# Scores of the first attention from two exact float32r parts per factor, two heads in the two row halves of TensorE, three banks in each ring

### What does this kernel compute?

```python
x = L0_attn_x                                     # 8 x 512 x 128
x = x + attn0(layernorm(x), Wq, bq, Wk, bk, ...)  # the part that is changed
x = x + ffn0(layernorm(x), ...)                   # top 2 of 8 experts, with a capacity
x = x + attn1(layernorm(x), ...)                  # causal, 16 heads of 64
x = x + ffn1(layernorm(x), ...)                   # top 4 of 8 experts

def attn0(x, ...):
    q, k, v = heads(x @ Wq.T + bq), heads(x @ Wk.T + bk), heads(x @ Wv.T + bv)   # 16 heads of 8
    a = softmax(einsum('bhnd,bhmd->bhnm', q, k) * 8 ** -0.5, axis=-1)
    o = einsum('bhnm,bhmd->bhnd', a, v)           # then x1 - lv * x2 and the output projection
```

### What was edited?

q and k are split in two float32r parts (high, and the exact rest) in place of three bf16 parts. Two heads share a stack: one in rows 0 to 31, the other in rows 64 to 95, with two further rows each for the two parts of the maxima. Scores have one head's 512 columns at a time, in a ring of three single banks, and a reduction of 512 columns each; the transposed scores have a ring of three banks too. On TensorE a matmul of `exp_` and one of `scores` stand in turn, in opposite row halves. The transfers into the stacks are issued by GpSimd, and the preparation begins three rounds earlier and has seven steps.

```diff
-        def scores(Gr, j, half):
-            if n >= 2:
-                PE.wait_ge(*s_mx.at(*s_mx.marks[n - 2]))
-            for q in range(2):
-                qb = 2 * half + q
-                ins = M.matmul(pS[s][:, 512 * q:512 * q + 512], qst[b % 2][0:96, h, 128 * qb:128 * qb + 128],
-                               kst[b % 2][0:96, h, :], start=True, stop=True)
-            ins.then_inc(*s_sc.inc(Gr, j, half))
+        def scores(Gr, c):
+            b, i, qb, a = Gr // 4, 2 * (Gr % 4) + c // 8, c % 8 // 2, c % 2
+            n, rows = s_sc.no[Gr, c], slice(64 * a, 64 * a + 32)
+            if n >= 3:
+                PE.wait_ge(*s_mx.at(*s_mx.marks[n - 3]))
+            M.matmul(bS[n % 3], qst[b % 2][rows, i, 128 * qb:128 * qb + 128], kst[b % 2][rows, i, :], start=True,
+                     stop=True).then_inc(*s_sc.inc(Gr, c))
...
         def exp_(Gr, kb, j):
-            if n >= 2:
-                PE.wait_ge(*s_ex.at(*s_ex.marks[n - 2]))
-            M.matmul(bST[n % 2][:, :], kst[b % 2][0:99, h, 128 * kb:128 * kb + 128], qst[b % 2][0:99, h, :],
-                     start=True, stop=True).then_inc(*s_st.inc(Gr, kb, j))
+            b, i, a = Gr // 4, 2 * (Gr % 4) + j // 2, j % 2
+            n, rows = s_st.no[Gr, kb, j], slice(64 * a, 64 * a + 34)
+            if n >= 3:
+                PE.wait_ge(*s_ex.at(*s_ex.marks[n - 3]))
+            M.matmul(bST[n % 3], kst[b % 2][rows, i, 128 * kb:128 * kb + 128], qst[b % 2][rows, i, :], start=True,
+                     stop=True).then_inc(*s_st.inc(Gr, kb, j))
...
-            V.tensor_reduce(mx[Gr % 2][:, c:c + 2], pS[n % 2][:, :].rearrange("p (a n) -> p a n", a=2), AX.X, ALU.max,
-                            negate=True).then_inc(*s_mx.inc(Gr, j, half))
+            V.tensor_reduce(mx[Gr % 2][:, col:col + 1], bS[n % 3], AX.X, ALU.max,
+                            negate=True).then_inc(*s_mx.inc(Gr, c))
...
-            for step in "0A1WP2B3":
-                if step in "0123":
-                    add("exp", Gr, kb, int(step))
-                elif step == "P" and before[0] >= 0:
-                    for j in range(4):
-                        add("pv", *before, j)
-                elif step in "AB" and Gr + 2 < NG:
-                    add("scores", Gr + 2, kb, 0 if step == "A" else 1)
-                elif step == "W" and (Gr < 2 or 4 * g + kb in PREP_AT):
-                    next(work, None)
+            four = quarter(Gr + 2, kb) if Gr + 2 < NG else []
+            for n, j in enumerate(JS):            # JS = (0, 2, 1, 3)
+                if n == 3:
+                    if Gr < 2 or 4 * g + kb in PREP_AT:
+                        next(work, None)
+                    if before[0] >= 0:
+                        for i in JS:
+                            add("pv", *before, i)
+                add("exp", Gr, kb, j)
+                for unit in four[n * len(four) // 4:(n + 1) * len(four) // 4]:
+                    add(*unit)
...
-    PREP_AT = (12, 14, 15, 0, 3, 5)
+    PREP_AT = (9, 11, 12, 13, 14, 1, 2)
...
+        def q_stack(b):                            # GpSimd; k_stack is like it
+            POOL.wait_ge(*a_dq[i].at(2 * (b // 2 + 1)))
+            if b >= 2:
+                POOL.wait_ge(*st_done(b - 2))
+            heads = dq[i].bitcast(F32R).rearrange("(i a) c n -> a c i n", a=2)
+            for a in range(2):
+                for n in range(2):
+                    at_ = 64 * a + 16 * n
+                    G.dma_start(qst[i][at_:at_ + 16, :, :], heads[a]).then_inc(*a_qs[i].inc())
+        def land(Gr):                              # GpSimd, one round after shift
+            for a in range(2):
+                G.dma_start(qst[b % 2][64 * a + 32:64 * a + 34, 2 * g:2 * g + 2, :],
+                            heads[a]).then_inc(*a_ms[i].inc())
...
-            V.tensor_copy(qkp[n][:, 1, :], rest).then_inc(*c_dve.inc())
-            after()
-            V.tensor_tensor(qkp[n][:, 2, :], rest, qkp[n][:, 1, :], ALU.subtract).then_inc(*s_low.inc(what, b))
```

More of the change, by code:

```diff
@@ L8 @@
 F32 = mybir.dt.float32
+F32R = mybir.dt.float32r
 BF16 = mybir.dt.bfloat16
@@ L29 @@
 NG = 4 * NB
+AR1_AT = 16512
 NPT = 8
@@ L36 @@
 QK_SCALE = 8 ** -0.5
+JS = (0, 2, 1, 3)
 BITS = list(range(28, -1, -2))
@@ L122, in prep, with quarter @@
         add("v", b)
+        add("q_stack", b)
         yield
+        add("k_stack", b)
+        yield
+    def quarter(Gr, kb):
+        return [("scores", Gr, 4 * kb + c) for c in (1, 3, 0, 2)]
     def project(b):
@@ L171, in schedule @@
     add("late")
-    for j in range(4):
-        add("scores", 0, j, 0)
-        add("scores", 0, j, 1)
+    for kb in range(4):
+        for unit in quarter(0, kb):
+            add(*unit)
     add("parts", 0)
     add("shift", 0)
-    for j in range(2):
-        add("scores", 1, j, 0)
-        add("scores", 1, j, 1)
-    PREP_AT = (12, 14, 15, 0, 3, 5)
+    add("land", 0)
+    for kb in range(2):
+        for unit in quarter(1, kb):
+            add(*unit)
+    PREP_AT = (9, 11, 12, 13, 14, 1, 2)
     work, proj, rout = iter(()), iter(()), []
@@ L197, in schedule @@
             before = (Gr, kb - 1) if kb else (Gr - 1, 3)
-            for step in "0A1WP2B3":
-                if step in "0123":
-                    add("exp", Gr, kb, int(step))
-                elif step == "P" and before[0] >= 0:
-                    for j in range(4):
-                        add("pv", *before, j)
-                elif step in "AB" and Gr + 2 < NG:
-                    add("scores", Gr + 2, kb, 0 if step == "A" else 1)
-                elif step == "W" and (Gr < 2 or 4 * g + kb in PREP_AT):
-                    next(work, None)
+            four = quarter(Gr + 2, kb) if Gr + 2 < NG else []
+            if Gr == 0 and kb < 2:
+                four = quarter(1, kb + 2) + four
+            for n, j in enumerate(JS):
[7 more added lines that the diff above has]
+                for unit in four[n * len(four) // 4:(n + 1) * len(four) // 4]:
+                    add(*unit)
             if kb == 0 and Gr > 0:
@@ L211, in schedule @@
                     add("shift", Gr + 1)
+            if kb == 1 and Gr > 0:
+                if ready:
+                    add("land", Gr + 1)
                     ready = False
-            if kb == 1 and Gr > 0:
                 add("fin", Gr - 1)
@@ L219, in schedule @@
                 add("clear", b, g)
[L220 to L226, removed]
+            if Gr == 0 and kb == 2:
+                add("parts", 1)
+                add("shift", 1)
+                add("land", 1)
             if kb >= 2:
@@ L240, in schedule @@
                 pass
-    for j in range(4):
+    for j in JS:
         add("pv", NG - 1, 3, j)
@@ L553, in program @@
     aT = sb("aT", [128, 512])
[L554 to L558, removed]
+    dq = [dram(f"dq{i}", [16, 16, 512]) for i in range(2)]
+    dk = [dram(f"dk{i}", [16, 24, 512]) for i in range(2)]
+    dm = [dram(f"dm{i}", [8, 512]) for i in range(2)]
+    bST = [bank[0][:, :], bank[1][:, :], pS[0][:, 0:512]]
+    bS, bO = [pS[0][:, 512:1024], pS[1][:, 0:512], pS[1][:, 512:1024]], bank[2]
     wx_at = [ar1[:, 5632:7168], ar2[:, 0:1536], ar2[:, 2048:3584], ar2[:, 3584:5120]]
@@ L634, in misc_free @@
         return (s_mact if was in s_mact.value else s_mdve).at(*was)
-    s_id = Signal(nc, "consts", [(n,) for n in ("zero_id", "zero_idb", "ones", "half", "identf", "identb", "v0z", "v0",
+    s_id = Signal(nc, "consts", [(n,) for n in ("zero_id", "ones", "half", "identf", "v0z", "v0",
                                                 "v1z", "v1", "mask0", "mask", "ustrict", "warm", "zrow")])
@@ L703, in program @@
     a_w0, a_rt, a_cst, a_w1, a_wqk, a_zr = (Load(nc, f"a_{n}") for n in ("w0", "rt", "cst", "w1", "wqk", "zr"))
-    a_zs, a_dq, a_dk, a_dm, a_qs, a_ks, a_ms, a_eo = (
-        [Load(nc, f"a_{n}{i}") for i in range(2)] for n in ("zs", "dq", "dk", "dm", "qs", "ks", "ms", "eo"))
+    a_ones = Load(nc, "a_ones")
+    a_dq, a_dk, a_dm, a_qs, a_ks, a_ms, a_eo = (
+        [Load(nc, f"a_{n}{i}") for i in range(2)] for n in ("dq", "dk", "dm", "qs", "ks", "ms", "eo"))
     a_zero = [Load(nc, f"a_zero{b}") for b in range(NB)]
@@ L726, in pv_done, with low_done @@
         return s_pv.at(4 * b + 3, 3, 3)
+    def low_done(what, b):
+        return s_kfree.at(0) if (what, b) == ("k", 0) else s_mdve.at(what, b)
     def hidden_last(p):
@@ L751, in late @@
         def late():
-            SP.wait_ge(*a_qs[0].at(3))
-            SP.wait_ge(*a_ks[0].at(3))
+            SP.wait_ge(*a_qs[0].at(4))
+            SP.wait_ge(*a_ks[0].at(4))
             for b in range(2, NB):
@@ L772, in q_rows @@
             i = b % 2
[L773 to L778, removed]
+            if b >= 2:
+                SP.wait_ge(*a_qs[i].at(4 * (b // 2)))
+            SP.wait_ge(*s_hi.at("q", b))
+            Q.dma_start(dq[i][:, 0:8, :], qkp[0][:, 0, :]).then_inc(*a_dq[i].inc())
@@ L780, in k_rows @@
+            SP.wait_ge(*low_done("q", b))
```

(126 more changed lines are left out.)

57 lines of the change are left out of this document (23 added, 34 removed).

### Where does the old version spend its time?

One profiled execution on the slowest core, in us unless ns is written; L12 is line 12 of the kernel. 1 busy time (PEld: TensorE's weight loads), 2 busy tenths in 40 slices (PEclk: granted clock), 3 DMA queues, 4 the chain that ended last, 5 costly groups with the idle time before them and its releaser, 6 DMA issues.

```text
span 1748.9 us, 27520 instructions
## 1 busy us (share of the span) xinstructions
PE 1625.3 (93%) x9447; PEld 938.8 (54%) x9447; DVE 1155.0 (66%) x3396; ACT 954.9 (55%) x2420; POOL 677.8 (39%) x1162
## 2 busy tenths in 40 slices
PE   1879999989898989998899999999999999999999
PEld 0223333333333978897456555565656565656776
DVE  2857978977874457654676777767676767673332
ACT  0356766766677423333565656656565656564443
POOL 2101331331335655546453544444453534342221
PEclk8689999999999999999999999999999999999999
DMA  6335325424512565567000000000000000000000
GB/s 135 128 94 128 85 67 132 108 61 114 134 46 84 175 192 171 181 194 245 17 13 1 12 3 7 7 4 10 1 13 1 13 1 1 1 1 1 19 13 19
DMA packets 74383, 115.13 MB, mean 66 GB/s; under 512 B 8428, under 2 KB 54766, under 8 KB 74142
## 3 DMA queue, kind: packets, MB, share of 16 engines
q1 hardware_dynamic: 58172, 56.55, 12.5%
q0 software_dynamic: 14016, 53.30, 9.9%
q10 hardware_dynamic: 2056, 3.51, 1.0%
HBM read 75.90 MB, written 37.42 MB: 65 GB/s over the span
## 4 chain that ended last, share of the span: by engine, by line
PE 75%; DVE 10%; issue 4%; POOL 4%; DMA 4%; ACT 3%; SPq 1%; POOLq 0%; DVEq 0%
PE pS L1080 8%; PE bank L1110 7%; PE bank L1093 7%; PE bank L933 7%; PE bank L924 7%; PE bank L1066 6%; PE pS L903 6%; PE bank L1119 3%; PE bank L1059 3%; PE bank L1170 2%; PE pS L1007 2%; PE pS L1008 2%; PE bank L858 2%; PE bank L1022 2%; PE pS L1135 2%
## 5 line engine op out<-in xcount | busy, mean ns | idle before, releaser
L2015 POOL TENSOR_SCALAR ar<-ar,rd 128x512 f32<-128x512 f32 (+3 forms) x512 | 264.6, 536 | 381.8 <-DVE rd L1792 381.7
L1324 ACT ACTIVATE ar<-ar,nm 128x512 f32<-128x512 f32 (+3 forms) x512 | 285.7, 558 | 200.8 <-DVE nm L1783 200.6
L1247 ACT ACTIVATE ar<-bank 128x512 f32<-128x512 f32 x512 | 295.8, 595 | 150.4 <-PE bank L924 137.8
L1495 DVE TENSOR_REDUCE mx<-pS 128x2 f32<-128x1024 f32 x256 | 305.0, 1216 | 92.0 <-PE pS L903 91.0
L1783 DVE CUSTOM_DVE_ANT_0 ar<-pS,maskf 128x512 f32<-128x512 f32 (+3 forms) x512 | 228.3, 483 | 29.1 <-PE pS L1080 28.7
L1093 PEld LDWEIGHTS bank<-identf,ar 128*128 128x128 f32 x1280 | 152.1, 142 | 120.1 <-issue 102.1
L924 PE MATMUL bank<-ar 99*128 99x512 bf16 x512 | 199.7, 393 | 6.6 <-DMA ar<-dm 2.4
L903 PE MATMUL pS<-ar 96*128 96x512 bf16 x512 | 163.7, 403 | 41.0 <-issue 29.6
L1093 PE MATMUL bank<-identf,ar 128*128 128x128 f32 x1280 | 187.1, 276 | 6.6 <-ACT ar L1334 4.2
L1080 PE MATMUL pS<-ar 64*128 64x512 f32 (+3 forms) x1024 | 172.8, 456 | 0.0
L1110 PE MATMUL bank<-ar 128*64 128x512 f32 (+3 forms) x1024 | 165.9, 445 | 0.6 <-DVE ar L1799 0.6
(11 more groups left out here) (253 smaller groups left out, 2528.1 us busy)
## 6 DMA issues: line engine op xcount, KB each, us to landing
rows_in<-zrow SPq DMA_DIRECT2D x16, 1024.0 KB, 5.4
ar<-dq SPq DMA_DIRECT2D x24, 384.0 KB
ar<-dk SPq DMA_DIRECT2D x21, 384.0 KB
dk<-qkp SPq DMA_DIRECT2D x35, 128.0 KB, 6.4
rows_out<-ar SPq DMA_DIRECT2D x35, 128.0 KB
dq<-qkp SPq DMA_DIRECT2D x24, 128.0 KB, 2.3
x<-in_x SPq DMA_DIRECT2D x8, 256.0 KB, 4.7
out<-x SPq DMA_DIRECT2D x8, 256.0 KB, 2.3
```

What stands on the lines that cost most here:

```text
L1247: S.activation(pt[n % NPT], bST[n % 2][:, :], ACT.Exp, scale=QK_SCALE).then_inc(*s_ex.inc(Gr, kb, j))
L1324: S.activation(p, p, ACT.Exp, bias=nm1[:, c:c + 1], scale=-1.0, accum_out=den1[:, c:c + 1]).then_inc(*s_e1.inc(u, a))
L1495: V.tensor_reduce(mx[Gr % 2][:, c:c + 2], pS[n % 2][:, :].rearrange("p (a n) -> p a n", a=2), AX.X, ALU.max, negate=True).then_inc(*s_mx.i ...
L2015: G.tensor_scalar(p, p, rd1[:, c + a:c + a + 1], 1.0, ALU.mult, ALU.mult).then_inc(*s_p1.inc(u, a))
```

### How long did it take before?

| | |
|---|---|
| median of three runs | 1753.56 us (1748.45 to 1756.46) |
| profiled execution | 1750.11 us, its span 1748.9 us |
| PE, DVE, ACT, POOL busy over the span | 93%, 66%, 55%, 39% |
| first and last start of an exp of the stage | 63.1 us, 559.3 us |
| stretch 63 to 562 us | PE busy 455.94, DVE 389.08, ACT 341.31, POOL 133.09 us; granted clock 0.95 |
| stretch 562 us to the end | PE busy 1150.08 of 1186.90 us; granted clock 0.99 |

### Faster or slower?

The edit cost 32.1% of the run time.

The kernel became slower by about a third: 2315.94 us median of nine runs (2311.55 to 2320.52) against 1753.3 us, the median of ten of the kernel before (1747.41 to 1757.66), a ratio of 1.3211 with a 95% interval of 1.319 to 1.3233. The profiled execution has a span of 2311.1 us.

What follows compares the result with a forecast made beforehand. VectorE was to set the pace: reductions 2.7 plus other passes 0.65 made 3.35 us a round, about 3.6 with a tenth for waits. Saving 0.3 us x 128, about 40 us, gave 1712 us, 8 in 10 between 1672 and 1752.

Steps and rivals of the forecast that it cites:

- TensorE loses work, as scores and transposed scores in opposite row halves overlap, and falls well under VectorE: First attention's rounds: float32r scores and transposed scores can overlap, so TensorE falls well under VectorE; no size given.
- A clock that falls as TensorE does less would take back only part: TensorE's clock: a fall as TensorE does less would take back only part of the gain; no size or chance of its own.
- float32r at float32's pace, near 1828 us, as the strongest way to slower: Eight scores a round, two passes of 0.635 us each: round about 4.5 us, kernel some 75 us slower; slower overall 0.11.
- Reductions at 0.69 us each, 2.7 us a round: VectorE, first attention: four single 512-column reductions cost about 2.7 us a round where two double ones cost 2.4.
- The earlier preparation takes away most of the 20.5 us of waits before scores: First attention: most of PE's 20.5 us of waits for a fresh stack, six times, should go; within the 3.9 us round.
- Start-up and later layers unchanged: Outside the first attention's rounds: start-up and the later layers keep their time, beside a saving of about 40 us.
- A round of 3.6 us once three banks cover the waits: First attention: 3.35 us a round plus a tenth for unmet waits, about 3.6 against 3.9 us, saving 0.3 us x 128.
- Late transfers into the stacks: Stack transfers coming late from GpSimd's queue would take back only part of the gain; no size or chance of its own.

### Why was the prediction wrong?

The forecast was 1712 us, 40 us faster; the kernel took 2315.94 us, 563 us slower.

**The main cause.** The scores use 32 rows and the transposed scores 34, in strict turn. TensorE treats the two as matmuls of different tile sizes, and that every score matmul follows one of another size costs most of the 563 us. With the scores alone widened to 34 rows, so that both kinds are alike, the kernel took 1814.05 us (1.0337 of before, 1.0273 to 1.0402) in place of 2315.94; with the transposed scores cut to 32 instead, 1835.7 us. (These kernels also scale the input of the exp, and those with widened rows have the spare rows set to zero.) Two rows are thus worth some 480 to 500 of the 563 us. That sizes count and not row numbers as such is read from three pairs: 32 and 34 rows in turn cost time, 128 and 64 rows in turn do, and the 96 and 99 rows of the kernel before do not, with starts 0.22 us apart. The rest of the loss goes with the thinness of the matmuls: with 64 rows in both kinds it took 1752.57 us and with 128 rows 1762.94 us, each beside 1752.74 us of the kernel before.

**How it costs.** First, a switch of size leaves the weight load uncovered and lets nothing overlap. With 128-row and 64-row matmuls in turn, starts were 0.43 us apart at full clock; of one size they were 0.23 us apart. Over eight matmuls and 128 rounds 0.20 us makes 205 us; TensorE's busy time in that kernel's stage was 241 us more than with 128 rows in both, and the kernel took 1977.63 us. The rest of the 241 us was not separated; that kernel's clock was 0.85 against 0.98. Second, the granted clock: in the changed kernel it was 0.53 over the stage, nearly always the lower of its two levels (1.2 GHz), where before it was 0.96 from 150 to 500 us, although TensorE is marked busy for 1066 of 1068 us. In both kernels it was 0.50 from 40 to 60 us; the kernel before then had 1.00 from 80 to 100 us, the changed one 0.66 there and 0.50 from 101 to 209 us. Starts are then 0.72 us apart, and the v products, which the change doesn't touch, take 1.86 us in place of 1.00. From 0.43 to 0.72 us eight times, and 0.86 us for the v products, are 3.2 us a round or some 400 us. The two parts, 1.6 us (0.43 less 0.23, eight times) and 3.2 us, make 4.8 us a round. The stage grew by 4.45 us; against the 4.8 stand the 43 us, 0.3 us a round, in which TensorE had been idle before and now was not.

The Trainium skill, "TensorEngine Tiling (Array Packing)", section Key Properties, says that changing the tiling mode, not just the tile, drains the engine. The traces agree in that a weight load of the next size is not hidden behind the last matmul, and they give a switch a price at full clock: 0.20 us for float32r, 0.10 us for bf16. That is about the length of the weight load, 0.18 and 0.10 us.

**Step by step.**

- *TensorE loses work, as scores and transposed scores in opposite row halves overlap, and falls well under VectorE.* This is the step that failed, and the prediction gave TensorE's own work no term in its sum. Opposite halves are not enough: none of 740 neighbouring pairs in the changed kernel starts less than 0.41 us apart, and TensorE set the pace, busy 1066 of 1068 us beside 428 us of VectorE. With 64 rows for both kinds pairs do overlap, two starts at 505.80 us. Even then TensorE did not fall well under VectorE: in the 495 us of that stage it was busy 438 us, VectorE 391.
- *A clock that falls as TensorE does less would take back only part.* Wrong in size and in cause. The clock stayed low while TensorE did more by the profile's mark, and it took about 400 us.
- *float32r at float32's pace, near 1828 us, as the strongest way to slower.* Not what happened. 512 columns took 0.43 us at 1.2 GHz, one column a cycle, and with 128 rows 0.23 us at 2.4 GHz. The price in it was misread too: 0.635 us is the marked length of one record of the v products, and these records overlap; eight of them take 1.00 us from the first start to the next matmul. Nor do the terms make the 4.5 us a round: eight scores of two such passes, halved for the overlap, are 5.1 us alone. The kernel came out slower, but not by this road.
- *Reductions at 0.69 us each, 2.7 us a round.* Right: 0.691 us.
- *The earlier preparation takes away most of the 20.5 us of waits before scores.* Right: neither the changed kernel nor the one with 64 rows has such a wait where these were looked for (200 to 1000 and 200 to 560 us). With 64 rows another took their place, as the last point says.
- *Start-up and later layers unchanged.* Nearly: the first exp came 7 us sooner, and the part behind the stage took 1187 us in both kernels.
- *A round of 3.6 us once three banks cover the waits.* The sum itself was rounded in the change's favour: 3.35 us and a tenth are 3.69 us, a saving of 27 us and not 40. It was not reached even with the loss repaired. With 64 rows the exps ran from 70.2 to 563.8 us, 3.86 us a round, against 3.88 before. Its trace shows TensorE waiting 24.0 us for the landing of the maxima in 360 us; the kernel before waited 17.4 us before scores there. Late transfers into the stacks, which the prediction named as a small risk, thus do show as a wait in the repaired kernel. How much that wait, the v products and the 512-column reductions each hold back was not tried.

**What stays open.** Why the clock is 0.71 to 0.79 with 32 or 34 rows in both kinds, 0.59 in the old bf16 kernel with 32 and 34, and 0.53 in the changed one is not settled beyond this: it is lower with thin matmuls, and more so if their sizes alternate. With one size of 34 rows it stayed at its lower level for 33 us behind a wait of TensorE of 4.1 us, where with 64 rows it was back some 6 us after a like wait; with 32 and 34 rows in turn it stayed there from 353 to 455 us, for one, with TensorE marked busy all the time. Whether 32 and 34 rows differ in it is open as well: one run with 34 rows took 1836.35 us, the single run with 32 took 1835.7. Thinness without alternation in the old kernel was not run.

### What carries over to other kernels?

Before matmuls are packed into parts of the array, see that neighbours have the same tile size (these runs show 32 and 34 rows to be of two sizes, 64 and 128 too, 96 and 99 of one); two spare rows for a side value can move a matmul into another size. Price a packed matmul at the clock it will be granted: a TensorE marked busy all the time may stand at half speed. Look at the granted clock beside the busy share first, and make a small run of the operation with only its row count changed.

### What did the runs show of the hardware?

- The granted clock over the stage went with the rows in use, at nearly the same list of matmuls: 0.98 with 128 rows, 0.93 with 64, 0.79 with 34, 0.71 with 32 and 0.53 with 32 and 34 in turn. These are single profiles, and the times of the kernels with 34 and with 32 rows do not tell those two apart.
- Few rows gain nothing in the time of one matmul: at full clock 512 columns of float32r started 0.23 us apart with 128 rows, and 0.24 us with 64 rows of one half (506.14 and 506.38 us). The Trainium skill, "TensorE: Matmul & The Clock Gate", Part 3, says that matmuls in different row groups run at once. The traces agree for one tile size (64 rows: both halves start at 505.80 us) and not for two in turn.
- A weight load of a float32r matmul took 0.18 us at full clock and 0.28 us at half, against 0.10 us for bf16. It is covered by a matmul in the same rows if the size stays (128 rows: starts 0.23 us apart), and by none if it changes.
- With the halves overlapping (64 rows) TensorE's busy time over the stage was 34 us less than with 128 rows (471.97 to 438.00 us), at a clock of 0.93 against 0.98, but the stage only 8 us shorter.
